# A block of dummy matmuls in several tile shapes between the first transposes and the first expert matmul

## What was changed

PE's program gets a function `keep_busy`, called once behind `turn(0)`. It multiplies raw expert weights (`src`, float32) or their high parts (`rnd`, fp32r) into six PSUM banks that the experts overwrite later; no result of it is used. It first waits until ScalarE has written all high parts (`s_wh`). Between the groups of matmuls PE waits, 18 times, on a semaphore (`s_busy`) that its own last matmul raises.

| group | tile: rows x columns of the weights | matmuls | columns moved in each | type |
|---|---|---|---|---|
| 1 | 128 x 128 | 24 | 480 | fp32r |
| 2 | 61 x 55, four places | 32 | 60 | f32 |
| 3 | 60 x 60, two places | 6 | 498 | f32 |
| 4 | 60 x 60, four places | 12 | 498 | f32 |
| 5 | 60 x 60 and 61 x 55 | 6 and 18 | 166 and 60 | f32 |
| 6 | 32 x 55, four places | 12 | 166 | f32 |
| 7 | 32 x 55, eight places | 24 | 166 | f32 |
| 8 | 32 x 83, four places | 12 | 166 | f32 |
| 9 | 55 x 32, eight places | 24 | 85 | f32 |
| 10 | 121 x 55, two places | 8 | 120 | f32 |
| 11, 12 | 128 x 128, the second with a stride of 12 | 4 and 4 | 128 | f32 |
| 13 | 128 x 128 | 3 | 480 | f32 |
| 14 | 64 x 128, two places | 8 | 480 | fp32r |
| 15, 16 | 128 x 128 | 4 and 4 | 480 and 512 | fp32r |
| 17, 18 | 128 x 120 | 4 and 4 | 384 and 192 | fp32r |
| 19 | 128 x 32 | 4 | 480 | fp32r |
| 20 | 64 x 64, two places | 8 | 480 | fp32r |

Groups 2 to 9 move 22,968 columns, groups 10 to 13 move 3,424, groups 14 to 20 move 15,872. The diff, without the groups that repeat the form of others:

```diff
-        s_wh, s_wl, s_const = sem("wh"), sem("wl"), sem("const")
+        s_wh, s_wl, s_const, s_busy = sem("wh"), sem("wl"), sem("const"), sem("busy")
...
+            def keep_busy():
+
+                src, rnd = raw.main[0], gate.hi
+                ps = bank[0:6]
+                pe.wait_ge(s_wh, len(units))
+                for n in range(24):
+                    pe.matmul(ps[0][:, 0:CH], rnd[:, 0:128], rnd[:, 0:CH], start=True, stop=True)
+                for n in range(8):
+                    for r in range(2):
+                        for c in range(2):
+                            last = pe.matmul(ps[r][64 * c:64 * c + 55, 60 * n:60 * n + 60], src[64 * r:64 * r + 61, 55 * n:55 * n + 55],
+                                      src[64 * r:64 * r + 61, 600:660], start=True, stop=True)
+                last.then_inc(s_busy, 1)
+                pe.wait_ge(s_busy, 1)
+                for n in range(3):
+                    for r in range(2):
+                        last = pe.matmul(ps[2][64 * r:64 * r + 60, 0:498], src[64 * r:64 * r + 60, 60 * n:60 * n + 60],
+                                  src[64 * r:64 * r + 60, 600:1098], start=True, stop=True)
+                last.then_inc(s_busy, 1)
+                pe.wait_ge(s_busy, 2)
+                for n in range(3):
+                    for r, c in ((0, 0), (1, 1), (1, 0), (0, 1)):
+                        last = pe.matmul(ps[2 + (r != c)][64 * c:64 * c + 60, 0:498], src[64 * r:64 * r + 60, 60 * n:60 * n + 60],
+                                  src[64 * r:64 * r + 60, 600:1098], start=True, stop=True)
+                last.then_inc(s_busy, 1)
+                pe.wait_ge(s_busy, 3)
...
+                for n in range(4):
+                    last = pe.matmul(ps[5][0:120, 0:192], rnd[:, 120 * n:120 * n + 120], rnd[:, 512:704], start=True, stop=True)
+                last.then_inc(s_busy, 1)
+                pe.wait_ge(s_busy, 17)
+                for n in range(4):
+                    last = pe.matmul(ps[4][0:32, 0:480], rnd[:, 32 * n:32 * n + 32], rnd[:, 512:992], start=True, stop=True)
+                last.then_inc(s_busy, 1)
+                pe.wait_ge(s_busy, 18)
+                for n in range(4):
+                    last = pe.matmul(ps[4][0:64, 0:480], rnd[0:64, 64 * n:64 * n + 64], rnd[0:64, 512:992], start=True, stop=True)
+                    last = pe.matmul(ps[5][0:64, 0:480], rnd[64:128, 64 * n:64 * n + 64], rnd[64:128, 512:992], start=True, stop=True)
             turn(0)
+            keep_busy()
             pe.wait_ge(s_wl, len(units))
             steps(pe, step)
```

More of the change, by code:

```diff
@@ L1104, in step @@
                         down(c - 1, 1 - u, fi // 3)
+            def keep_busy():
[23 more added lines that the diff above has]
+                pe.wait_ge(s_busy, 3)
+                for n in range(3):
+                    for r in range(2):
+                        last = pe.matmul(ps[2][64 * r:64 * r + 60, 166 * n:166 * n + 166], src[64 * r:64 * r + 60, 60 * n:60 * n + 60],
+                                  src[64 * r:64 * r + 60, 600:766], start=True, stop=True)
+                    for k in range(3):
+                        for r in range(2):
+                            last = pe.matmul(ps[4 + r][64 - 64 * r:64 - 64 * r + 55, 180 * (n % 2) + 60 * k:180 * (n % 2) + 60 * k + 60],
+                                      src[64 * r:64 * r + 61, 55 * k:55 * k + 55],
+                                      src[64 * r:64 * r + 61, 800:860], start=True, stop=True)
+                last.then_inc(s_busy, 1)
+                pe.wait_ge(s_busy, 4)
+                for n in range(3):
+                    for r in range(4):
+                        last = pe.matmul(ps[r // 2][64 * (r % 2):64 * (r % 2) + 55, 166 * n:166 * n + 166],
+                                  src[32 * r:32 * r + 32, 55 * n:55 * n + 55], src[32 * r:32 * r + 32, 600:766],
+                                  start=True, stop=True)
+                last.then_inc(s_busy, 1)
+                pe.wait_ge(s_busy, 5)
+                for n in range(3):
+                    for r in range(4):
+                        for c in range(2):
+                            last = pe.matmul(ps[r][64 * c:64 * c + 55, 166 * n:166 * n + 166],
+                                      src[32 * r:32 * r + 32, 55 * n:55 * n + 55], src[32 * r:32 * r + 32, 600:766],
+                                      start=True, stop=True)
+                last.then_inc(s_busy, 1)
+                pe.wait_ge(s_busy, 6)
+                for n in range(3):
+                    for r in range(4):
+                        last = pe.matmul(ps[r][0:83, 166 * n:166 * n + 166],
+                                  src[32 * r:32 * r + 32, 83 * n:83 * n + 83], src[32 * r:32 * r + 32, 600:766],
+                                  start=True, stop=True)
+                last.then_inc(s_busy, 1)
+                pe.wait_ge(s_busy, 7)
+                for n in range(3):
+                    for c in range(4):
+                        for r in range(2):
+                            last = pe.matmul(ps[4 + r][32 * c:32 * c + 32, 85 * n:85 * n + 85],
+                                      src[64 * r:64 * r + 55, 32 * n:32 * n + 32], src[64 * r:64 * r + 55, 600:685],
+                                      start=True, stop=True)
+                last.then_inc(s_busy, 1)
+                pe.wait_ge(s_busy, 8)
+                for n in range(4):
+                    for c in range(2):
+                        last = pe.matmul(ps[0][64 * c:64 * c + 55, 120 * n:120 * n + 120],
+                                  src[0:121, 55 * n:55 * n + 55], src[0:121, 600:720], start=True, stop=True)
+                strided = src[:, 0:1536].rearrange("p (a b) -> p a b", b=12)[:, 0:128, 0]
+                last.then_inc(s_busy, 1)
+                pe.wait_ge(s_busy, 9)
+                for n in range(4):
+                    last = pe.matmul(ps[1][:, 128 * n:128 * n + 128], src[:, 128 * n:128 * n + 128], src[:, 600:728], start=True, stop=True)
+                last.then_inc(s_busy, 1)
+                pe.wait_ge(s_busy, 10)
+                for n in range(4):
+                    last = pe.matmul(ps[1][:, 128 * n:128 * n + 128], src[:, 128 * n:128 * n + 128], strided, start=True, stop=True)
+                last.then_inc(s_busy, 1)
+                pe.wait_ge(s_busy, 11)
+                for n in range(3):
+                    last = pe.matmul(ps[3][:, 0:480], src[:, 128 * n:128 * n + 128], src[:, 600:1080], start=True, stop=True)
+                last.then_inc(s_busy, 1)
+                pe.wait_ge(s_busy, 12)
+                for n in range(4):
+                    for r in range(2):
+                        last = pe.matmul(ps[2 + r][:, 0:480], rnd[64 * r:64 * r + 64, 128 * n:128 * n + 128],
+                                  rnd[64 * r:64 * r + 64, 600:1080], start=True, stop=True)
+                last.then_inc(s_busy, 1)
+                pe.wait_ge(s_busy, 13)
+                for n in range(4):
+                    last = pe.matmul(ps[4][:, 0:480], rnd[:, 128 * n:128 * n + 128], rnd[:, 512:992], start=True, stop=True)
+                last.then_inc(s_busy, 1)
+                pe.wait_ge(s_busy, 14)
+                for n in range(4):
+                    last = pe.matmul(ps[5][:, 0:512], rnd[:, 128 * n:128 * n + 128], rnd[:, 512:1024], start=True, stop=True)
+                last.then_inc(s_busy, 1)
+                pe.wait_ge(s_busy, 15)
+                for n in range(4):
+                    last = pe.matmul(ps[4][0:120, 0:384], rnd[:, 120 * n:120 * n + 120], rnd[:, 512:896], start=True, stop=True)
+                last.then_inc(s_busy, 1)
+                pe.wait_ge(s_busy, 16)
+                for n in range(4):
+                    last = pe.matmul(ps[5][0:120, 0:192], rnd[:, 120 * n:120 * n + 120], rnd[:, 512:704], start=True, stop=True)
+                last.then_inc(s_busy, 1)
+                pe.wait_ge(s_busy, 17)
+                for n in range(4):
+                    last = pe.matmul(ps[4][0:32, 0:480], rnd[:, 32 * n:32 * n + 32], rnd[:, 512:992], start=True, stop=True)
+                last.then_inc(s_busy, 1)
+                pe.wait_ge(s_busy, 18)
+                for n in range(4):
+                    last = pe.matmul(ps[4][0:64, 0:480], rnd[0:64, 64 * n:64 * n + 64], rnd[0:64, 512:992], start=True, stop=True)
+                    last = pe.matmul(ps[5][0:64, 0:480], rnd[64:128, 64 * n:64 * n + 64], rnd[64:128, 512:992], start=True, stop=True)
```

## What the kernel has to compute

```python
def _L0_ffn_ref(x, shared_gate, ..., router_w, routing_bias):
    def _expert(x, gw, uw, dw):
        return jax.nn.silu(x @ gw) * (x @ uw) @ dw
    shared_out = _expert(x, shared_gate, shared_up, shared_down)
    routing_probs = jax.nn.sigmoid(x @ router_w + routing_bias)
    scores, indices = jax.lax.top_k(routing_probs, K)
    scores = scores / scores.sum(axis=-1, keepdims=True)
    combine_w = (jax.nn.one_hot(indices, E, dtype=x.dtype) * scores[..., None]).sum(axis=-2)
    g = jnp.einsum('bsh,ehi->ebsi', x, routed_gate)
    u = jnp.einsum('bsh,ehi->ebsi', x, routed_up)
    h = jax.nn.silu(g) * u
    out_e = jnp.einsum('ebsi,eih->ebsh', h, routed_down)
    combined = jnp.einsum('ebsh,bse->bsh', out_e, combine_w)
    return shared_out + combined
...
    h = h + _L0_attn_ref(_layernorm(h, axis=-1), ...)
    h = h + _L0_ffn_ref(_layernorm(h, axis=-1), ...)
```

## The kernel as it stood

| | us |
|---|---|
| median of 3 runs (lowest, highest) | 2563.47 (2563.23, 2566.12) |
| the profiled execution: its own time | 2561.21 |
| its span in the profile | 2559.4 |
| PE busy | 2488.2 (97% of the span) |
| VectorE (DVE) busy | 1787.0 (70%) |
| ScalarE (ACT) busy | 1123.2 (44%) |
| granted TensorE clock, mean over the span (1 is full speed) | 0.986 |

### Its profile

How to read it: one execution, slowest core, us unless ns; L and a number is a source line. 1 busy time by engine, 2 the same in 40 slices (tenths; PEclk the granted TensorE clock), 3 DMA queues, 4 the chain that set the end, 5 groups by cost and what they waited for, 6 DMA issues and landing times. The chain is left out here.

```text
span 2559.4 us, 61856 instructions
## 1 busy us (share of the span) xinstructions
PE 2488.2 (97%) x20864; PEld 2355.1 (92%) x20864; DVE 1787.0 (70%) x5534; ACT 1123.2 (44%) x3855; POOL 794.0 (31%) x1760
## 2 busy tenths in 40 slices
PE   8699999999999999999999997899999999999998
PEld 8599999999999999999999997799999999999997
DVE  4577777777777777777777775767676767676763
ACT  3255555555555555555555555333333333333331
POOL 2355445454555455544555453000000000000000
PEclk9799999999999999999999998999999999999998
DMA  5012000000000000000000000101010101011100
GB/s 166 13 40 61 16 18 17 15 16 18 17 14 16 18 18 14 18 16 18 15 16 16 18 17 25 25 21 33 21 32 21 32 21 33 22 31 26 27 21 18
DMA packets 83075, 65.22 MB, mean 25 GB/s; under 512 B 7882, under 2 KB 82586, under 8 KB 82978
## 3 DMA queue, kind: packets, MB, share of 16 engines
q1 hardware_dynamic: 81922, 63.06, 8.9%
q0 software_dynamic: 1056, 1.07, 0.2%
HBM read 46.06 MB, written 18.04 MB: 25 GB/s over the span
## 5 line engine op out<-in xcount | busy, mean ns | idle before, releaser
L489 ACT ACTIVATE at_ex<-at_bank,at_shift 120x165 f32<-120x165 f32 x1088 | 417.6, 392 | 223.2 <-POOL at_shift L423 221.4
L658 PE MATMUL at_bank<-co_kron,at_ex 121*83 121x120 f32 (+1 forms) x4352 | 509.2, 266 | 0.0
L646 PE MATMUL at_bank<-at_kt,at_qg 128*120 128x166 f32 x2176 | 493.6, 308 | 5.0 <-DVE at_qg_r L615 4.9
L647 PE MATMUL at_bank<-at_kt_r,at_qg_r 128*120 128x166 f32 x2176 | 484.8, 304 | 0.0
L658 PEld LDWEIGHTS at_bank<-co_kron,at_ex 121*83 121x83 f32 (+1 forms) x4352 | 476.3, 152 | 0.3 <-issue 0.3
L429 POOL TENSOR_TENSOR at_ex<-at_ex,at_scale 120x495 f32<-120x495 f32 (+1 forms) x384 | 370.8, 966 | 168.7 <-DVE at_scale L564 168.6
L891 ACT ACTIVATE ex_act_g<-ex_bank 128x480 f32<-128x480 f32 x264 | 150.8, 571 | 608.4 <-PE ex_bank L96 608.4
L646 PEld LDWEIGHTS at_bank<-at_kt,at_qg 128*120 128x120 f32 x2176 | 339.4, 183 | 22.3 <-issue 16.6
L1014 DVE TENSOR_TENSOR ex_hid<-ex_act_g,ex_bank 128x480 f32<-128x480 f32 x264 | 171.2, 649 | 262.4 <-ACT ex_act_g L891 262.2
L647 PEld LDWEIGHTS at_bank<-at_kt_r,at_qg_r 128*120 128x120 f32 x2176 | 353.0, 183 | 0.0
L557 DVE TENSOR_REDUCE at_neg_max<-at_bank 120x3 f32<-120x495 f32 (+1 forms) x384 | 240.7, 627 | 139.7 <-PE at_bank L647 139.4
(11 more groups left out here) (199 smaller groups left out, 5305.0 us busy)
## 6 DMA issues: line engine op xcount, KB each, us to landing
ex_h<-h_scratch SPq DMA_DIRECT2D x22, 360.0 KB, 3.8
ex_hres<-h_scratch SPq DMA_DIRECT2D x22, 360.0 KB, 3.8
out<-ex_y SPq DMA_DIRECT2D x88, 90.0 KB, 1.7
em_x<-in_xT SPq DMA_DIRECT2D x32, 216.0 KB, 2.6
at_tok<-in_txt SPq DMA_DIRECT2D x64, 96.0 KB
at_res<-in_txt SPq DMA_DIRECT2D x64, 96.0 KB
h_scratch<-at_hout SPq DMA_DIRECT2D x64, 96.0 KB
at_tok<-h_scratch SPq DMA_DIRECT2D x64, 27.8 KB
```

Source lines behind the costliest of these rows:

```text
L489: last = act.activation(ex[0:HQ, j % EX, k, :], ps_s[b][0:HQ, k * SE:k * SE + S], ACT.Exp, bias=shift[:, b, k:k + 1], accum_out=total[:, b ...
L646: pe.matmul(out, qg[:, pa, t * HQ:(t + 1) * HQ], kt[:, pa, :], start=True, stop=False)
L647: last = pe.matmul(out, qg_r[:, pa, t * HQ:(t + 1) * HQ], kt_r[:, pa, :], start=False, stop=True)
L658: last = pe.matmul(bank_[b][0:keys.stop - keys.start, n * HQ:(n + 1) * HQ], ex[0:HQ + 1, j % EX, n, keys], kron[:], start=True, stop=True)
```

## Measured

New time over old: 1.0104, so slower.

| | before | after |
|---|---|---|
| median, us (lowest, highest; 4 runs each) | 2563.35 (2561.76, 2566.12) | 2589.03 (2586.09, 2596.72) |
| the profiled execution: its own time | 2561.21 | 2589.01 |
| its span | 2559.4 | 2587.2 |
| PE busy | 2488.2 | 2517.3 |
| VectorE busy | 1787.0 | 1786.8 |

The kernel became slower: the ratio is 1.0104, with a 95% interval of 1.0080 to 1.0127, or 20.5 to 32.6 us of 2563.35.

A forecast was written before the change was run, and what follows sets the result against it. The prediction took the kernel to be bound by TensorE (PE busy 97%); the block's terms sum to 31 us, less 3.6 of idle and 2.3 of clock gain, so the experts end 25 us later: 2589 us, range 2583 to 2599.

The forecast's parts named there:

- Where PE is waiting, and what for: Between transposes and experts: PE idles 3.56 us until VectorE, which splits the remaining weights first, writes the last token operand.
- The clock gain of 2.3 us: First expert matmuls: dummy work raises the granted clock early, making some 12 matmuls 0.19 us cheaper each, 2.3 us in all.
- The first 24 matmuls, 6.6 us: Start of the block: 8 matmuls at 0.40 us before the clock rises, then 16 at 0.21 us, about 6.6 us.
- The small tiles, groups 2 to 9, 10.7 us and eight waits: Small tiles in the block: 22,968 columns at the attention's 0.46 ns each, 10.7 us; waits about 0.2 us each.
- factor of 1.8: Small tiles in the block: overlap implied by pricing float32 columns at 0.84 ns, but 0.46 ns in small tiles.
- The full-width float32 columns, 2.9 us: Full-width float32 matmuls in the block: 3,424 columns at 0.84 ns each, twice the rounded cost, take 2.9 us.
- The other rounded groups, 7 us and six waits: Rounded matmuls after the first 24: 15,872 columns at 0.21/480 us each take 7 us; waits about 0.2 us each.
- Eighteen waits of 0.2 us: Between groups of the block: PE's eighteen waits for its own last matmul, about 0.2 us each, add 4 us.
- The rival of the forecast: Block costs only the idle and clock gain through overlap, ending near 2563 us; chance 0.01 within 0.2%, 0.01 faster.
- the bounds of 20 and 34 us: Delay of the experts' end, forecast at 25 us: 20 to 34, from block sums of 26 (more overlap) to 40 (none).

## Review

### Why the prediction was right, and where two of its terms were not

The main cause of the slowdown is PE's own time in the block. The dummy matmuls take 33.9 us between the last transpose and the first expert matmul, where PE had been idle for 3.56 us, and the experts behind them are bound by PE: the stretch from the first transpose to the third expert step grew from 12.42 to 40.51 us, 28.1 us, beside a measured difference of 25.7 us in the medians (interval 20.5 to 32.6). With the first 24 dummy matmuls alone the kernel took 2561.15 us, the same as the kernel before beside it (ratio 1.0003, 0.9993 to 1.0012). With the matmuls of groups 3 and 4 made to run one after another, which is 10 us more of work, the same stretch grew by another 9.75 us, and one execution took 2601.39 us. Nothing that the block leaves behind, in the clock, the banks or later stages, added to it: in the 926 us behind the third step, up to the last 20 us of the kernel, PE was busy for 917.74 us before and after.

Point by point:

- *Where PE is waiting, and what for.* Right: the forecast took 3.56 us of idle behind VectorE, and with the block that wait is gone.
- *The clock gain of 2.3 us.* Right for the matmuls alone: from the start of the first expert matmul to that of the twentieth it was 6.59 us before and 4.24 us with the block, 2.35 us less. But up to the third step it was 7.02 and 5.13 us, 1.9 us less. When the matmuls run faster, PE has to wait 0.50 us for the first hidden units, which hang on ScalarE's table load and activation. With only 8 dummy matmuls in the idle time, this wait grew to 1.80 us and left 0.6 us of the gain.
- *The first 24 matmuls, 6.6 us.* They took 6.78 us.
- *The small tiles, groups 2 to 9, 10.7 us and eight waits.* The forecast had 12.5 us with the waits, and 12.4 us were measured; but this is two errors that cancel. The forecast read two recorded instructions of 166 columns in 0.28 us as two float32 matmuls, 0.84 ns a column. A float32 matmul is recorded as two instructions, so that was one matmul: 1.7 ns a column. The same misreading stood in the price of the attention's small tiles, 0.077 us from a count of 1536, which counts records. On the other side it took the overlap of tiles too low, as a factor of 1.8, the ratio of its own two prices. It had divided the busy time of one of two forms that run interleaved; in the timeline 48 records of those tiles take 2.46 us, 0.103 us for a matmul of two records or 0.62 ns a column, a factor of 2.7 under 1.7 ns. The tiles of the block run side by side in two, four or eight places. Twelve of 498 columns took 2.82 us in four places and 10.29 us when all were put into one.
- *The full-width float32 columns, 2.9 us.* This is the term that failed, by the same misread price, and nothing cancelled it: groups 10 to 13 (group 10 in two places) took 7.17 us with four waits, where the forecast had 3.8 us. With the weights of groups 11 to 13 rounded, those three fell from 6.07 to 2.62 us.
- *The other rounded groups, 7 us and six waits.* The forecast had 8.3 us, and 7.5 us were measured: two of the groups, with 7,680 of the columns, run in two places side by side, which it left out and which was worth some 1.7 us; the rest cost some 0.9 us more than forecast.
- *Eighteen waits of 0.2 us.* The forecast named no row for this price. With nine of them taken out PE was 2.24 us quicker, 0.25 us a wait, so 4.5 us for 18 where 4 were forecast.

The sum of the block was forecast at 31 us and came out at 33.9 us; less the idle and the clock gain the delay was forecast at 25 us and came out at 28.1 us. That the predicted time of 2589 us met the median of 2589.03 us is luck in two ways. The path was right, but two wrong prices cancelled: with the price of a float32 column read rightly and the factor of 1.8 kept, the sum would have been 13.6 us larger, a time near 2602 us and outside the range of 2583 to 2599 (the bounds of 20 and 34 us give only 2597.5 us at the top). And 28.1 us over 2563.5 us would be 2591.6 us; the measured difference is 2.4 us smaller, within the variation from one execution to the next, which the last section describes. The rival of the forecast, a block so short by overlap that its gains pay for it, is out by its own terms: the block outlasted the idle by 30 us.

The Trainium skill, "FP8 and Floating Point Precision", section "TensorE Precision Notes", says that true float32 makes four passes through the array. The runs agree: 1.68 ns a float32 column against 0.45 ns of a rounded one (matmuls of 480 columns 0.218 us apart at the full clock), 3.7 times as much.

### What to carry to other kernels

Work put into an engine's idle time is free only as far as the idle goes. Here that was 3.56 us, and what stood beyond it was passed on to all that follows, because that engine bounds it. Before pricing a matmul by a count in the trace, find how many records one matmul of the program leaves, whether its neighbours lie in other places of the array, and whether its busy time overlaps that of other lines. And what a higher clock can give back ends at the next chain: with eight dummy matmuls, which all but fill the idle, the third step came 0.6 us earlier where the faster matmuls alone would have given 2.4 us, since the activation behind it was then the last to be ready.

### What the runs showed of the hardware

- A float32 matmul leaves two records. Its cost was 1.68 ns for each column in one place of the array, 3.7 times the rounded type, and tiles of 60 rows and 60 columns in four places ran together: twelve matmuls took 2.82 us, and 10.29 us in one place.
- A moving operand read with a stride of 12 elements cost more: four float32 matmuls of 128 columns took 2.11 us, from start to start of the groups, in place of 1.22 us with packed columns. With the rounded type it was 0.92 against 0.72 us. Only this stride was looked at.
- The clock at the end of the attention differs between executions of the same instructions. The attention's last matmuls in small tiles fell into a stretch at 1.00 in one profile and at 0.50 in the other. One line of each timeline of PE, the kernel before and then after:

```profile
1580.58 2.46 PE L671 MATMUL at_bank<-at_am,at_vz 83*32 83x166 f32 x48 [0.80 <-DVE at_hout L602]
```

```profile
1581.03 4.28 PE L671 MATMUL at_bank<-at_am,at_vz 83*32 83x166 f32 x48 [0.80 <-DVE at_hout L602]
```

The windows of PE beside them, of the kernel before and then of the kernel after:

```profile
1582.00:1583.00 1.00, 1.00 (x16) 1.00 0.12 39
1583.00:1584.00 1.00, 0.05 (x2) 1.00 0.00 0
1584.00:1586.00 2.00, 1.65 (x10) 0.71 0.00 0
```

```profile
1580.00:1581.00 1.00, 0.23 (x3) 1.00 0.00 0
1581.00:1582.00 1.00, 0.97 (x21) 0.72 0.23 75
1582.00:1583.00 1.00, 1.00 (x20) 0.50 0.14 42
```

In both, PE had been partly idle just before. In the second the clock fell some 3 us earlier, the same 48 instructions took 1.8 us more, and the experts began 2.7 us later. Why it fell earlier is open. In the seven profiles of this study these 48 instructions took 2.46 us in three and 4.10 to 4.47 us in four, and kernels with and without groups 2 to 20 are in both sets. Whole times spread further: 19 executions of the kernel before took 2557.53 to 2564.53 us. One execution's time therefore can't show a difference of a few us in this kernel, and a stretch of the trace has to be compared instead.
